# A macaron transformer block on one core: order of work in the last feed-forward layer, and the attention phase's GpSimd sums in pieces

## The chip, the core and the metric

The kernel runs on one NeuronCore of a Trainium2 chip. The metric is the time of one execution on the device, in microseconds (us). The engines of the core are called as in the profile: PE is TensorE (PEld its weight loads), DVE is VectorE, ACT is ScalarE, POOL is GpSimd and SP is SyncE, which here only issues DMAs.

## What is computed

The input `x` is 8 x 256 tokens of width 256 (8 batches of 256 rows). Three layers follow each other, each on a layer-normalised `x` and added to it:

```
x = x + 0.5 * ffn(layernorm(x))     # 64 routed experts, top 4, capacity 64, and 2 shared experts
x = x + attn(layernorm(x))          # 16 heads of 128, 4 key/value groups, 256 x 256 scores per batch and head
x = x + 0.5 * ffn(layernorm(x))     # the same ffn again
```

In `ffn` each token goes to its 4 best experts (`silu(xb @ Wg) * (xb @ Wu) @ Wd`, at most 64 tokens per expert over all 2048 tokens, in token order), and to the shared experts, whose hidden width is 512 in all.

## The kernel before

There are four phases: setup, the first ffn, attention, and the last ffn. Between two phases all engines meet. Most products are made of three matrix products of split numbers (`split_product`, lines L60 to L62: low by high, high by low, high by high). The order of work of every engine is written out by hand in Python, and semaphores join the engines.

**Attention** (`attention_phase`, L1737 on) walks over 8 batches of 16 heads in a software pipeline. In a step, PE does the transposes of the probabilities of head c+2 (L1966), the queries of head c+5, the scores of c+4, the output projection of head c (L1992) and the value product of c+1. DVE does, among others, `outputs` (L2196), `normalised` (reciprocal L2189 and the scaling of half of the probabilities, L2191), `transposed` (L2175), `queries` (L2181) and `maxima` (L2170). When the 16 heads of a batch are through, DVE adds the batch's accumulated output in PSUM to `x` (L2227), at the end of the step of head 15. The step of head 0 of the next batch then starts with `outputs`, and goes on to the moments of the finished batch for the last layer (`route_early`, L215, behind a drain). PE's first output product of a new batch waits for that addition.

POOL works beside it. For every batch it gathers 8 rows per partition of the first ffn's expert results from DRAM (`gather_rows`, L1720), weighs and sums them into `x` (`pool_combine`, L1728 to L1734), computes the normalisation of a batch (`pool_scale`, L226 to L230), adds the output bias (L1866), and scatters the finished batches' rows to the expert slots of the last layer (`pool_dispatch`, L427, 8 DMAs a batch). The dispatch of batch 6 is the last thing in the phase, that of batch 7 stands in the last phase.

**The last ffn** (`last_ffn_phase`) computes the shared experts in one round per batch and the routed experts in 16 steps of four experts ("quads"). A round b is on PE: gate and up products of half 0 of the hidden width (`pe_gate_up`), the transposes of batch b+1, gate and up of half 1, then the down products of both halves (`pe_down`, L489). ACT makes the tanh (L469). DVE makes the hidden values of a half in two instructions (`dve_hidden`, L476 and L480), the low part of the next batch's columns (`dve_lo`, L256) and adds the round's result to `x` (`dve_add`, L497). The routing of batch 7 is threaded through rounds 0 to 2: logits after round 0, `dve_choose` after round 1, `dve_place` after round 2, then the dispatch on POOL. SP loads the expert weights from the phase's start, and the slots once all rows are scattered (L593). The quads begin after `EARLY` rounds; the other rounds follow them. When the quads are done, SP loads the routed results of all 8 batches, and DVE adds them to `x` (`routed`, L1692 to L1696). `AFTER` says behind which round's hidden values which batch is added; the rest come last:

```
    EARLY = 5
    AFTER = {5: (0,), 6: (1, 2), 7: (3, 4)}
```

## Time and profile before

| | |
|---|---|
| median of 3 runs | 881.9 us (881.36 to 883.09) |
| the profiled execution | 882.18 us, of which its span (first to last instruction) 880.4 us |
| PE busy | 788.9 us (90%) |
| DVE busy | 615.6 us (70%) |
| ACT busy | 521.3 us (59%) |
| POOL busy | 335.9 us (38%) |
| mean granted TensorE clock | 0.976 of full |

Busy times are sums over the span; matmuls are pipelined and their ends are modelled, so a busy PE is not PE at its peak. A wait is put down to what released it. In the timeline, DVE instructions that follow each other at once overlap by some 0.1 us as shown.

### The profile page before, as it was taken

The page shows a single profiled execution, that of the slowest core. Times are in us where ns is not written, and L with a number is a line of the kernel's source. Part 1 is how long each engine was busy: PE and PEld are TensorE (multiplying, and loading weights), DVE is VectorE, ACT ScalarE, POOL GpSimd, SP SyncE. Part 2 cuts the span into 40 slices and gives each one's busy share as a digit, 9 for nine tenths or more (in the row PEclk, how much of TensorE's full clock was granted, in tenths as well). Part 3 has the DMA queues.
Part 4 walks back from the last instruction along what each step waited for, and adds up shares of the span by engine and source line. Part 5 has one row for each costly group of instructions (what it writes and reads, how often), then busy time and mean ns, then how long its engine had stood idle before and what let it go on. Part 6 is the DMA issues. An engine that isn't in the chain of part 4 may idle for free. (4 is left out here: it accounts for less than half of the span.)

```text
span 880.4 us, 20106 instructions
## 1 busy us (share of the span) xinstructions
PE 788.9 (90%) x6713; PEld 737.1 (84%) x6713; DVE 615.6 (70%) x1587; ACT 521.3 (59%) x1410; POOL 335.9 (38%) x404
## 2 busy tenths in 40 slices
PE   2996999967999998998998998998999968999893
PEld 2895788857998998997998998998999958888782
DVE  5674433737877878877888887888888853545467
ACT  3552544226877877876777877777777753235410
POOL 3777750444313507506416515515304030026610
PEclk9999899989999999999999999999999998999997
DMA  9570796456900101101000000000000009925475
GB/s 288 201 262 19 231 339 217 156 142 210 303 25 2 37 14 51 40 11 46 26 25 30 26 25 23 26 26 17 1 2 9 2 7 286 289 66 168 130 311 181
DMA packets 86209, 93.98 MB, mean 107 GB/s; under 512 B 6825, under 2 KB 78635, under 8 KB 85907
## 3 DMA queue, kind: packets, MB, share of 16 engines
q1 hardware_dynamic: 76688, 72.30, 25.9%
q0 software_dynamic: 9216, 20.17, 7.3%
q8 instruction: 58, 0.95, 0.4%
q14 instruction: 53, 0.43, 0.2%
q10 hardware_dynamic: 194, 0.14, 0.1%
HBM read 63.84 MB, written 38.34 MB: 116 GB/s over the span
## 5 line engine op out<-in xcount | busy, mean ns | idle before, releaser
L427 POOL DMA_INDIRECT slot_x<-all_route_xn,route_scatter_at x64 | 63.2, 987 | 241.6 <-DVE all_route_xn L418 224.6
L2069 ACT ACTIVATE attn_prob<-attn_ps_s,attn_neg_max 128x256 f32<-128x256 f32 x256 | 118.6, 470 | 41.9 <-DVE attn_neg_max L2170 41.8
L2090 ACT ACTIVATE attn_ot_hi<-attn_ps_o,all_bias 128x256 fp32r<-128x256 f32 x128 | 60.7, 474 | 68.3 <-PE attn_ps_o L62 63.4
L1966 PE MATMUL attn_ps_pt<-all_ident,attn_prob 128*128 128x128 f32 x512 | 78.2, 275 | 18.3 <-DVE attn_prob L2191 14.3
L2175 DVE TENSOR_TENSOR attn_prob_t_lo<-attn_ps_pt,attn_prob_t_hi 128x512 fp32r<-128x512 f32 x128 | 87.4, 683 | 0.4 <-ACT attn_prob_t_hi L2077 0.4
L2170 DVE TENSOR_REDUCE attn_neg_max<-attn_ps_s 128x2 f32<-128x512 f32 x128 | 87.0, 680 | 0.0
L2196 DVE SCALAR_TENSOR_TENSOR attn_ot_lo<-attn_ps_o,all_bias,attn_ot_hi 128x256 fp32r<-128x256 f32 x128 | 61.3, 479 | 35.2 <-ACT attn_ot_hi L2090 34.5
L1992 PE MATMUL attn_ps_y<-all_wo_hi,attn_ot_lo 128*128 128x256 f32 x256 | 76.0, 297 | 3.1 <-DVE attn_ot_lo L2196 3.0
L2077 ACT ACTIVATE attn_prob_t_hi<-attn_ps_pt 128x512 fp32r<-128x512 f32 x128 | 76.6, 598 | 0.3 <-PE attn_ps_pt L1966 0.3
L1966 PEld LDWEIGHTS attn_ps_pt<-all_ident,attn_prob 128*128 128x128 f32 x512 | 58.2, 141 | 21.7 <-DVE attn_prob L2191 17.2
L2191 DVE TENSOR_SCALAR attn_prob<-attn_prob,attn_row_rec 128x256 f32<-128x256 f32 x128 | 66.6, 520 | 13.6 <-issue 1.8
L60 PE MATMUL attn_ps_s<-attn_keys_hi,attn_qt_lo 128*128 128x256 f32 x256 | 73.0, 285 | 0.0
L62 PE MATMUL attn_ps_s<-attn_keys_hi,attn_qt_hi 128*128 128x256 f32 x256 | 72.9, 285 | 0.0
L61 PE MATMUL attn_ps_s<-attn_keys_lo,attn_qt_hi 128*128 128x256 f32 x256 | 72.8, 284 | 0.0
L61 PE MATMUL attn_ps_o<-attn_prob_t_lo,attn_vals_hi 128*128 128x256 f32 x256 | 72.7, 284 | 0.0
L62 PE MATMUL attn_ps_o<-attn_prob_t_hi,attn_vals_hi 128*128 128x256 f32 x256 | 72.7, 284 | 0.0
L60 PE MATMUL attn_ps_o<-attn_prob_t_hi,attn_vals_lo 128*128 128x256 f32 x256 | 72.6, 284 | 0.0
L1992 PE MATMUL attn_ps_y<-all_wo_hi,attn_ot_hi 128*128 128x256 f32 x256 | 72.5, 283 | 0.0
L1992 PE MATMUL attn_ps_y<-all_wo_lo,attn_ot_hi 128*128 128x256 f32 x256 | 72.4, 283 | 0.0
L2083 ACT ACTIVATE attn_prob<-attn_prob,attn_row_rec 128x256 f32<-128x256 f32 x128 | 67.0, 523 | 6.5 <-DVE attn_row_rec L2189 6.1
L1720 POOL DMA_INDIRECT attn_gathered<-slot_y,all_slot_at x56 | 57.4, 1025 | 29.0 <-issue 29.0
L2062 ACT ACTIVATE attn_qt_hi<-attn_ps_q,all_bias 128x256 fp32r<-128x256 f32 x128 | 62.1, 485 | 2.0 <-PE attn_ps_q L62 1.9
(378 smaller groups left out, 2613.0 us busy)
## 6 DMA issues: line engine op xcount, KB each, us to landing
routed<-all_zeros SPq DMA_DIRECT2D x4, 2048.0 KB, 15.6
experts_weights<-routed SPq DMA_DIRECT2D x8, 1024.0 KB, 13.3
slot_x<-all_zeros SPq DMA_DIRECT2D x2, 2144.0 KB, 15.0
experts_slot_in<-slot_x SPq DMA_DIRECT2D x16, 268.0 KB, 2.9
ffn_weights<-in_L_ffn_Wg SPq DMA_DIRECT2D x16, 256.0 KB, 4.5
ffn_weights<-in_L_ffn_Wu SPq DMA_DIRECT2D x16, 256.0 KB, 5.0
ffn_weights<-in_L_ffn_Wd SPq DMA_DIRECT2D x16, 256.0 KB, 6.0
slot_y<-ffn_slot_out SPq DMA_DIRECT2D x16, 256.0 KB, 5.3
```

The costliest lines, as they stand in the source:

```text
L60: pe.matmul(out, left[1], right[0], start=start, stop=False)
L61: pe.matmul(out, left[0], right[1], start=False, stop=False)
L62: return pe.matmul(out, left[0], right[0], start=False, stop=stop)
L427: pool.indirect_dma_start(self.W["slot_x"], bass.IndirectOffsetOnAxis(ap=self.scatter_at[n][:, jk:jk + 1], axis=0), self.columns.xn[n][:, ...
L1966: mm = pe.transpose(ps_pt[c % 2][:, t, j * P:(j + 1) * P], prob[c % 2][:, j, t * P:(t + 1) * P], W["ident"][:, :])
L1992: mm = pe.matmul(ps_y[:, j, :], l, r, start=(h == 0 and j == 0 and n == 0), stop=(h == H - 1 and n == 2), skip_group_check=True)
L2069: op = act.activation(prob[c % 2][:, j, :], ps_s[c % 2][:, j, :], ACT.Exp, bias=neg_max[c % 2][:, j:j + 1], accum_out=row_sum[c % 2][:, j: ...
L2077: act.activation(prob_t[c % 2][0][:, :, :], ps_pt[c % 2][:, :, :], ACT.Copy).then_inc(pt_hi, 1)
L2083: act.activation(prob[c % 2][:, 1, :], prob[c % 2][:, 1, :], ACT.Copy, scale=row_rec[c % 2][:, 1:2]).then_inc(p1_ready, 1)
L2170: dve.tensor_reduce(neg_max[c % 2][:, :], ps_s[c % 2][:, :, :], AX.X, ALU.max, negate=True).then_inc(max_ready, 1)
L2175: dve.tensor_tensor(prob_t[c % 2][1][:, :, :], ps_pt[c % 2][:, :, :], prob_t[c % 2][0][:, :, :].bitcast(F32), ALU.subtract).then_inc(pt_re ...
L2191: dve.tensor_scalar(prob[c % 2][:, 0, :], prob[c % 2][:, 0, :], row_rec[c % 2][:, 0:1], None, ALU.mult).then_inc(p0_ready, 1)
```

## The change

Seven things are done. (1) In the last ffn four rounds stand ahead of the quads and four behind them (`EARLY` 5 to 4), and the routed sums are spread over rounds 5 to 7 in twos, with batches 6 and 7 after the last round. (2) The down product of half 1 of a round moves into the next round, behind its half 0 and transposes; the round's addition to `x` moves with it. A semaphore now counts down products by halves. (3) POOL's sum of gathered rows is cut into instructions of 256 elements a partition: 8 multiplications, 4, 2 and 2 additions, in place of one each of 2048, 1024, 512 and 512; the bias addition in two. (4) The sum of batch b+3 stands right behind its gather, one turn of the loop earlier. (5) The dispatch of batch 6 moves from the end of attention into the last phase, behind the `pool_scale` of batch 7. (6) DVE's addition of the attention output to `x` moves from the end of the step of head 15 to the next step, behind its `outputs`. (7) Two small tiles of scatter indices move to the tiles that live throughout.

```diff
-        if half == 1:
-            mm.then_inc(self.y_psum, 1)
+        mm.then_inc(self.down_psum, 1)
...
-    EARLY = 5
-    AFTER = {5: (0,), 6: (1, 2), 7: (3, 4)}
+    EARLY = 4
+    AFTER = {4: (), 5: (0, 1), 6: (2, 3), 7: (4, 5)}
+    SUMMED = 6
...
                 columns1.pool_scale(pool, LAST)
+                router.pool_dispatch(pool, LAST - 1, 0)
                 router.pool_dispatch(pool, LAST, 1)
...
                     shared.pe_gate_up(pe, b, u, 0)
                     if exists(b + 1):
                         columns.pe_transposes(pe, b + 1, 1 - u)
+                    if b not in (0, EARLY):
+                        shared.pe_down(pe, b - 1, 1)
                     between()
                     shared.pe_gate_up(pe, b, u, 1)
                     late()
-                    for half in range(2):
-                        shared.pe_down(pe, b, half)
+                    shared.pe_down(pe, b, 0)
...
                     shared.dve_hidden(dve, b, 0)
                     if exists(b + 1):
                         columns.dve_lo(dve, b + 1, 1 - u)
+                    if b not in (0, EARLY):
+                        shared.dve_add(dve, b - 1)
                     between()
                     shared.dve_hidden(dve, b, 1)
                     close()
-                    shared.dve_add(dve, b)
...
-    pool.tensor_tensor(gathered[:, :, :], gathered[:, :, :], weight[:, :].unsqueeze(2).to_broadcast([P, J * K, D]), ALU.mult)
+    for jk in range(J * K):
+        pool.tensor_tensor(gathered[:, jk, :], gathered[:, jk, :], weight[:, jk:jk + 1].to_broadcast([P, D]), ALU.mult)
     pool.drain()
-    pool.tensor_tensor(rows[:, :, 0:2, :], rows[:, :, 0:2, :], rows[:, :, 2:4, :], ALU.add)
+    for k in range(K // 2):
+        for j in range(J):
+            pool.tensor_tensor(rows[:, j, k, :], rows[:, j, k, :], rows[:, j, k + K // 2, :], ALU.add)
     pool.drain()
...
                 def step(i, c):
                     if exists(i, c):
                         outputs(i, c)
+                    if c > 0 and c % H == 0:
+                        add(2 * i + c // H - 1)
...
-                    if c >= 0 and c % H == H - 1:
-                        b = 2 * i + c // H
-                        dve.wait_ge(bias_added, at(b + 1))
-                        dve.wait_ge(y_psum, at(H * (b + 1)))
-                        dve.tensor_tensor(X[:, b, :, :], ps_y[:, :, :], X[:, b, :, :], ALU.add).then_inc(x_added, 1)
```

POOL, one turn of the attention loop, before (`attn_gathered` are the gathered rows, `all_x` is `x`):

```order
L226 TENSOR_TENSOR route_scale_shift<-route_variance,all_half 128x2
L228 TENSOR_TENSOR route_scale_shift<-route_minus_mean,route_scale_shift 128x2
L230 COPY all_norm<-route_scale_shift 128x4
L1728 TENSOR_TENSOR attn_gathered<-attn_gathered,all_weight 128x2048
L1730 TENSOR_TENSOR attn_gathered<-attn_gathered 128x2x512
L1732 TENSOR_TENSOR attn_gathered<-attn_gathered 128x2x256
L1734 TENSOR_TENSOR all_x<-all_x,attn_gathered 128x512
L226 TENSOR_TENSOR attn_scale_shift<-attn_variance,all_half 128x2
L228 TENSOR_TENSOR attn_scale_shift<-attn_minus_mean,attn_scale_shift 128x2
L230 COPY attn_norm<-attn_scale_shift 128x4
L1866 TENSOR_TENSOR all_x<-all_x,all_bo 128x512
L1720 DMA attn_gathered<-slot_y,all_slot_at 128x256 x8
L427 DMA slot_x<-all_route_xn,route_scatter_at 4096x268 x8
```

The same turn after the change, with the sum now behind the next gather:

```order
L226 TENSOR_TENSOR route_scale_shift<-route_variance,all_half 128x2
L228 TENSOR_TENSOR route_scale_shift<-route_minus_mean,route_scale_shift 128x2
L230 COPY all_norm<-route_scale_shift 128x4
L226 TENSOR_TENSOR attn_scale_shift<-attn_variance,all_half 128x2
L228 TENSOR_TENSOR attn_scale_shift<-attn_minus_mean,attn_scale_shift 128x2
L230 COPY attn_norm<-attn_scale_shift 128x4
L1883 TENSOR_TENSOR all_x<-all_x,all_bo 128x256 x2
L1727 DMA attn_gathered<-slot_y,all_slot_at 128x256 x8
L1736 TENSOR_TENSOR attn_gathered<-attn_gathered,all_weight 128x256 x8
L1740 TENSOR_TENSOR attn_gathered<-attn_gathered 128x256 x4
L1743 TENSOR_TENSOR attn_gathered<-attn_gathered 128x256 x2
L1746 TENSOR_TENSOR all_x<-all_x,attn_gathered 128x256 x2
L427 DMA slot_x<-all_route_xn,all_scatter_at 4096x268 x8
```

The sum has left its place between the two normalisations, and stands between the gather and the scatter (L427), in pieces.

POOL around the start of the last phase (the branch rows are the phase's end), before:

```order
L226 TENSOR_TENSOR route_scale_shift<-route_variance,all_half 128x2
L228 TENSOR_TENSOR route_scale_shift<-route_minus_mean,route_scale_shift 128x2
L230 COPY all_norm<-route_scale_shift 128x4
L427 DMA slot_x<-all_route_xn,route_scatter_at 4096x268 x8
L1834 UNCONDITIONAL_BRANCH
L1609 UNCONDITIONAL_BRANCH
L226 TENSOR_TENSOR route_scale_shift<-route_variance,all_half 128x2
L228 TENSOR_TENSOR route_scale_shift<-route_minus_mean,route_scale_shift 128x2
L230 COPY all_norm<-route_scale_shift 128x4
L427 DMA slot_x<-all_route_xn,route_scatter_at 4096x268 x8
L623 DMA routed<-experts_slot_out,experts_row_at 8192x256 x32
```

And after the change:

```order
L226 TENSOR_TENSOR route_scale_shift<-route_variance,all_half 128x2
L228 TENSOR_TENSOR route_scale_shift<-route_minus_mean,route_scale_shift 128x2
L230 COPY all_norm<-route_scale_shift 128x4
L1847 UNCONDITIONAL_BRANCH
L1609 UNCONDITIONAL_BRANCH
L226 TENSOR_TENSOR route_scale_shift<-route_variance,all_half 128x2
L228 TENSOR_TENSOR route_scale_shift<-route_minus_mean,route_scale_shift 128x2
L230 COPY all_norm<-route_scale_shift 128x4
L427 DMA slot_x<-all_route_xn,all_scatter_at 4096x268 x16
L622 DMA routed<-experts_slot_out,experts_row_at 8192x256 x32
```

The 8 scatters of batch 6 have moved from ahead of the phase's end to behind it: 16 in a row.

DVE in the last phase, from the hidden values of the second round behind the quads (round 6 before), before:

```order
L476 SCALAR_TENSOR_TENSOR ffn_shared_tanh<-ffn_shared_tanh,ffn_ps_gate_up 128x512
L480 TENSOR_TENSOR ffn_shared_hidden<-ffn_shared_tanh,ffn_ps_gate_up 128x512
L256 TENSOR_TENSOR ffn_xt1lo<-ffn_ps_xt,ffn_xt1hi 128x512
L476 SCALAR_TENSOR_TENSOR ffn_shared_tanh<-ffn_shared_tanh,ffn_ps_gate_up 128x512
L480 TENSOR_TENSOR ffn_shared_hidden<-ffn_shared_tanh,ffn_ps_gate_up 128x512
L1692 TENSOR_TENSOR ffn_sums<-experts_weights 128x1024
L1694 TENSOR_TENSOR ffn_total<-ffn_sums 128x512
L1696 TENSOR_TENSOR all_x<-all_x,ffn_total 128x512
L1692 TENSOR_TENSOR ffn_sums<-experts_weights 128x1024
L1694 TENSOR_TENSOR ffn_total<-ffn_sums 128x512
L1696 TENSOR_TENSOR all_x<-all_x,ffn_total 128x512
```

The second round behind the quads (round 5) after the change:

```order
L476 SCALAR_TENSOR_TENSOR ffn_shared_tanh<-ffn_shared_tanh,ffn_ps_gate_up 128x512
L480 TENSOR_TENSOR ffn_shared_hidden<-ffn_shared_tanh,ffn_ps_gate_up 128x512
L256 TENSOR_TENSOR all_xt_lo<-ffn_ps_xt,all_xt_hi 128x512
L496 SCALAR_TENSOR_TENSOR all_x<-ffn_ps_y,all_x 128x512
L476 SCALAR_TENSOR_TENSOR ffn_shared_tanh<-ffn_shared_tanh,ffn_ps_gate_up 128x512
L480 TENSOR_TENSOR ffn_shared_hidden<-ffn_shared_tanh,ffn_ps_gate_up 128x512
L1697 TENSOR_TENSOR ffn_sums<-experts_weights 128x1024
L1699 TENSOR_TENSOR ffn_total<-ffn_sums 128x512
L1701 TENSOR_TENSOR all_x<-all_x,ffn_total 128x512
L1697 TENSOR_TENSOR ffn_sums<-experts_weights 128x1024
L1699 TENSOR_TENSOR ffn_total<-ffn_sums 128x512
L1701 TENSOR_TENSOR all_x<-all_x,ffn_total 128x512
```

Before, one batch had been added in the round ahead of it; now the first two are added here, and the round's addition (L497, now L496) stands inside the next round.

## Rows read from the trace of the kernel before

**Rows 1.** Page, its list of DMA issues: KB each, median us to landing.

```profile
experts_slot_in<-slot_x SPq DMA_DIRECT2D x16, 268.0 KB, 2.9
```

**Rows 2.** Groups by line: busy us, mean ns of one, idle before.

```profile
L2191 DVE TENSOR_SCALAR attn_prob<-attn_prob,attn_row_rec 128x256 f32<-128x256 f32 x128 | 66.6, 520 | 13.6 <-issue 1.8
...
L1728 POOL TENSOR_TENSOR attn_gathered<-attn_gathered,all_weight 128x2048 f32<-128x2048 f32 x7 | 25.2, 3601 | 3.5 <-DMA attn_gathered<-slot_y,all_slot_at 3.5
L1730 POOL TENSOR_TENSOR attn_gathered<-attn_gathered 128x1024 f32<-128x1024 f32 x7 | 16.6, 2376 | 1.0
```

**Rows 3.** Timeline of POOL and DVE, second batch's sum: start, duration (us), instruction.

```profile
279.21 3.60 POOL L1728 TENSOR_TENSOR attn_gathered<-attn_gathered,all_weight 128x2048 f32<-128x2048 f32 x1
...
280.81 2.14 DVE L2191 TENSOR_SCALAR attn_prob<-attn_prob,attn_row_rec 128x256 f32<-128x256 f32 x1
...
285.90 1.01 DVE L2191 TENSOR_SCALAR attn_prob<-attn_prob,attn_row_rec 128x256 f32<-128x256 f32 x1
```

**Rows 4.** Waits of PE, 240 to 722 us: total us, times, longest.

```profile
PE attn_ps_pt L1966 <- DVE attn_prob L2191: 10.5, 11, 1.6
...
PE attn_ps_q L60 <- DVE attn_qt_lo L2181: 3.9, 13, 0.3
```

**Rows 5.** Timeline of PE, during the first batch's sum; idle before it in brackets.

```profile
207.27 0.66 PE L1966 MATMUL attn_ps_pt<-all_ident,attn_prob 128*128 128x128 f32 x4 [3.03 <-DVE attn_prob L2191]
```

**Rows 6.** Windows: busy of each engine, then the granted clock (PEclk).

```profile
200.00:220.00 20.00, 15.85 (x118) 15.08 (x118) 14.78 (x28) 12.91 (x40) 8.53 (x4) 0.91 0.62 206
410.00:430.00 20.00, 18.14 (x137) 17.50 (x136) 16.89 (x36) 14.01 (x41) 10.69 (x10) 0.91 0.01 1
720.00:740.00 20.00, 13.53 (x80) 12.10 (x78) 6.25 (x17) 5.91 (x12) 4.85 (x7) 0.83 0.68 190
```

**Rows 7.** Timeline of DVE and POOL, later in a batch.

```profile
316.55 0.48 DVE L2196 SCALAR_TENSOR_TENSOR attn_ot_lo<-attn_ps_o,all_bias,attn_ot_hi 128x256 fp32r<-128x256 f32 x1 [0.48 <-ACT attn_ot_hi L2090]
...
331.97 1.02 POOL L427 DMA_INDIRECT slot_x<-all_route_xn,route_scatter_at  x1 [23.09 <-DVE all_route_xn L418]
```

**Rows 8.** Timeline of ACT and DVE at the start of a batch.

```profile
271.36 0.48 ACT L2090 ACTIVATE attn_ot_hi<-attn_ps_o,all_bias 128x256 fp32r<-128x256 f32 x1 [0.76 <-PE attn_ps_o L62]
...
272.10 0.47 DVE L2196 SCALAR_TENSOR_TENSOR attn_ot_lo<-attn_ps_o,all_bias,attn_ot_hi 128x256 fp32r<-128x256 f32 x1
...
272.96 0.75 DVE L215 BATCH_NORM_STATS2 route_stats<-all_x 128x6 f32 x2 [0.39 <-issue]
```

**Rows 9.** Timeline of DVE and POOL at the end of attention.

```profile
722.34 0.69 DVE L2227 TENSOR_TENSOR all_x<-attn_ps_y,all_x 128x512 f32<-128x512 f32 x1 [1.14 <-PE attn_ps_y L1992]
...
723.70 0.97 POOL L427 DMA_INDIRECT slot_x<-all_route_xn,route_scatter_at  x1 [0.30 <-issue]
```

**Rows 10.** Timeline of DVE, PE and SP, last phase up to the quads.

```profile
737.22 0.69 DVE L480 TENSOR_TENSOR ffn_shared_hidden<-ffn_shared_tanh,ffn_ps_gate_up 128x512 f32<-128x512 f32 x1
...
740.60 0.68 DVE L256 TENSOR_TENSOR route_xt_lo<-ffn_ps_t,route_xt_hi 128x512 fp32r<-128x512 f32 x1
...
763.84 0.69 DVE L497 SCALAR_TENSOR_TENSOR all_x<-ffn_ps_y,all_x 128x512 f32<-128x512 f32 x1 [2.08 <-PE ffn_ps_y L489]
...
771.93 1.99 PE L489 MATMUL ffn_ps_y<-all_shared_down,ffn_shared_hidden 128*128 128x256 f32 x8 [0.45 <-DVE ffn_shared_hidden L480]
...
779.47 20.38 SPq L593 DMA_DIRECT2D experts_slot_in<-slot_x  x8
...
784.11 0.62 PE L645 MATMUL ffn_ps_xt<-all_ident,experts_slot_in 128*128 128x128 f32 x4
```

**Rows 11.** Timeline of PE and DVE behind the quads.

```profile
834.91 0.39 PE L60 MATMUL ffn_ps_gate_up<-ffn_xt1hi,all_gate_lo 128*128 128x256 f32 x1 [1.76 <-ACT experts_slot_out L714]
...
853.54 1.22 DVE L1692 TENSOR_TENSOR ffn_sums<-experts_weights 128x1024 f32<-128x1024 f32 x1
...
869.47 1.22 DVE L1692 TENSOR_TENSOR ffn_sums<-experts_weights 128x1024 f32<-128x1024 f32 x1
...
877.23 0.69 DVE L1696 TENSOR_TENSOR all_x<-all_x,ffn_total 128x512 f32<-128x512 f32 x1
```

More of the change, by code:

```diff
@@ L1641, in _ @@
                     round_(b, b % 2)
+                shared.pe_down(pe, LAST, 1)
             @block.scalar
@@ L1712, in _ @@
                     round_(b, b % 2, close=lambda: [routed(r) for r in AFTER[b]])
-                for b in range(EARLY, NB):
+                shared.dve_add(dve, LAST)
+                for b in range(SUMMED, NB):
                     routed(b)
@@ L2266, in macaron @@
             "norm1": m.sb("norm1", [P, NB, 2, J]),
+            "scatter_at": [m.sb(f"scatter_at{n}", [P, J * K], U32) for n in range(2)],
             "passed_pe": m.sem("passed_pe"),
```

46 lines of the change are left out of this document (30 added, 16 removed).

## The prediction, made before the changed kernel had run

> **What bounds the kernel now.** I read the slices of the page, then the windows and the waits of PE, then the timeline. For most of the span PE is the bound: in the attention phase it is busy all but some 20 us of 480. So I look there only at what PE waits for. The end of the kernel is another matter: from 845.8 us DVE works almost without a pause until 877.9 us, while PE has done its last product at about 865 us, so the tail is DVE's.
>
> In attention the longest idle times of PE come from one DVE instruction, the scaling of half of the probabilities (L2191), which the transposes need. PE waited for it 10.5 us in 11 waits, up to 1.6 us, and 3.9 us in 13 waits for the queries that follow it on DVE [rows 4]. The instruction takes 0.35 us when it is alone, but 0.52 us in the mean of 128, 21.8 us too much in all [rows 2]. The timeline says when: in the sum of the second batch, POOL multiplies 2048 elements in 3.60 us, until 282.81, and the L2191 that began at 280.81 ended at 282.95. The next long one began at 285.90 and took 1.01 us, until 0.15 us past the end of a POOL addition [rows 3]. All twelve L2191 over 0.37 us from 226 us on lie in a sum, two per sum. The second costs PE nothing (there is slack of 0.6 us or more), the first costs 0.93 to 1.62 us and, just behind it, 0.34 us for the queries.
>
> **POOL's pieces (3, 4).** Six sums in the loop: the first waits are 0.93, 1.62, 1.52, 1.63, 1.60 and 1.61 us, sum 8.9 us (10.5 less five waits of 0.2 to 0.4 us at batch starts, [rows 4]), and six times 0.335 us behind them, 2.0 us: 10.9 us. A piece of 256 elements takes an eighth of 3.60 us to a quarter of 2.38 us [rows 2], plus a start cost: 0.5 to 0.75 us. An L2191 that meets one waits at most that. The sum now falls later in the batch, between the gather's end at about 309 us and the scatter at 331.97, a gap of 23.09 us on POOL [rows 7]; 16 pieces take 10.5 to 12 us, so the scatter, behind the new wait for the gather on POOL, is not late even if the gather needs 6 us to land. In that stretch DVE is idle 0.48 us before L2196 [rows 7] and as much again before the reciprocal, in each step, more than a piece. I take the 10.9 us as gained whole; the bounds are 10.9 and, with three collisions of 0.3 us on the path in each of six sums, 5.5.
>
> The first batch's sum falls on the phase's start, where the steps are a chain with no slack: PE waited 3.03 us [rows 5], of which some 0.8 us are the usual wait there. Pieces leave some delay: gain 2.3 us (0.5 to 3).
>
> The clock: in 200 to 220 and in 410 to 430 us the granted clock was 0.91 of full [rows 6], that is half of full for 3.6 us each, at 1.2 of 2.4 GHz, after waits of that kind (and, in the second, after the pause at the loop's end). At half clock PE does half its work, so 1.8 us are lost each. Like waits elsewhere left it at full, so I take 2.2 us (0 to 3.6).
>
> **The moved addition (6).** It costs the same 0.6 us of DVE, in another place. Now it starts at once while ACT still makes the high output part, 271.36 to 271.84; `outputs` follows at 272.10, and the moments 0.86 us later, behind the drain [rows 8]. Moved, `outputs` can start at 271.90, the addition at 272.30, and the moments, which now wait for an instruction of 0.69 us (the same addition stands in [rows 9]) instead of 0.47, at 273.37: 0.4 us late. At the batch starts PE already waits for DVE, so this lands on PE: five starts of seven, 2.0 us lost. At the two starts behind the loop's branch DVE waited for ACT anyway. Bounds 0 and 2.9.
>
> **The end of attention (5).** DVE ended at 723.03, POOL's last scatter at 724.67 [rows 9]. Without it the phase ends 1.6 us earlier. The 8 scatters move behind the `pool_scale` of batch 7; POOL is then idle until the last dispatch, and 10.3 us fit in front of it. Gain 1.6 us.
>
> **The last phase up to the quads (1, 2).** Before, PE came to the quads at 784.11 with the slots just there: SP issued them at 779.47 [rows 10]. With a round less PE comes about 14 us sooner, so the slots now decide, and they hang on the routing of batch 7. Its columns' low part starts right behind the hidden values of 737.22 (0.6 us), at 737.83, and not at 740.60 behind the down products and the addition [rows 10]: 2.8 us sooner. Up to the second half of round 2, PE has one half down product more in its way than before (1.65 us), but three pauses less (0.7 us for hidden values as at 771.93, [rows 10], and two of 0.3 in front of the routing's products): nearly even. `dve_place` then no longer stands behind the addition at 763.84, which had waited 2.08 us [rows 10]: 2.8 us sooner. Together 5.2 us (I add the rest of the pauses and the extra product: -2.8 + 1.65 - 1.4 - 2.8). The slots are issued 5.2 us sooner and land 2.9 us [rows 1] to 3.6 us later, and PE starts 6.2 to 6.9 us sooner: 6.5 us gained.
>
> PE is then idle for some 7 us before the quads. At the phase's start a pause of 5 us left the clock of 720 to 740 us at 0.83 [rows 6], half for 6.8 us, 4 of them in work. At the quads' start part of that time is latency, so I charge 1.5 us (0 to 2.5).
>
> **Behind the quads (1, 2).** PE starts at 834.91, and DVE ended its last sum at 877.23 + 0.69, 43.0 us later [rows 11]. The same stretch after the change: DVE comes out of the second round's hidden values 0.9 us sooner than 853.54 - 834.91 = 18.6 us, at 17.7. Then it has all eight sums to do, 2.82 us each (three from 869.47 to 877.92, [rows 11]), 22.6 us, the hidden values of two rounds (5.5), one low part and three additions (2.4), and one wait of 0.9 for PE in the last round: 31.4 us. It ends at 49.1, 6.2 us later (5.4 to 7).
>
> **Sum.** -10.9 - 2.3 - 2.2 + 2.0 - 1.6 - 6.5 + 1.5 + 6.2 = -13.8 us. The profiled execution took 882.2 us, 0.3 above the median; so 868.4 in its terms, and I say 868.3. The small tiles (7) cost nothing. The last ffn alone (-6.5 + 1.5 + 6.2) gains nothing: the gain is attention's.
>
> **Rivals.** *The pieces don't free DVE.* Pieces of one kind follow each other without a drain, and no row shows DVE getting in between two such large POOL instructions: both long L2191 ended where POOL drained [rows 3]. If a run of pieces counts as one, the eight multiplications last 4 us or more, longer than the step, so one L2191 always meets them and waits 2 us in the mean, less 0.9 of slack, and another meets the additions. Then attention gains nothing, and the other terms without the clock are +2.0 - 1.6 - 6.5 + 1.5 + 6.2 = +1.6: 883.8, slower. It decides from where PE waits about 1.6 us a sum again; up to 890 if the L2191 falls on a run's start.
> The Trainium skill (GPSIMD Engine Reference, 2.1 Instruction dispatch) speaks for this rival: it says that a GpSimd core goes on to the next instruction when its own share is done, with no barrier between instructions. Against it the skill (SBUF — State Buffer, Who interferes with whom) has DVE and GpSimd take a shared port pair by instruction, each for its whole length, by which a waiting DVE gets in after one piece and the sum above stands.
>
> *A partial gain*: collisions of pieces in the loaded steps reach PE, the lower bounds of attention and clock: -5.5 - 0.5 + 2.9 - 1.6 - 5.5 + 2.5 + 7 = -0.7, and halfway to the forecast 875.
>
> *The tail ends sooner*: one sum less stands behind the last addition. If the tail were bound by its last piece alone, it would gain 2.8 us and not lose 6.2: 859.5. Against it, DVE is packed from 853.54 on [rows 11], and a round more is behind the quads.
>
> **Chances.** Forecast 0.68 (864 to 873 its own range), partial gain 0.13, pieces don't free DVE 0.12, better than 864 0.07. Range 862 to 879: it leaves out the second rival's slow end and the short tail. A difference of 0.2% (1.8 us) is about what can be told from none here. Faster 0.86, same 0.05, slower 0.09.
>
> **What would show it.** L2191 at most 1.1 us long, its mean near 0.37 us; no PE waits over 1 us for it from 226 us on; moments at batch starts 0.4 us behind; the phase's end at about DVE's last addition; PE idle some 7 us before the first slot transposes and the clock half behind them; DVE unbroken over the last 31 us, and PE's start of the shared rounds 49 us before its end. The prediction is wrong if long L2191 stay, or if the slots come later than 5 us sooner, since each us there is a us of the end.

## The result, and the profile of the changed kernel

The changed kernel takes 875.3 us (median of 4 runs, 873.8 to 877.9) against 882.5 us for the kernel before (4 runs, 881.4 to 884.1): ratio 0.9924, 95% interval 0.9895 to 0.9952. It is faster by 7.2 us, where 13.8 us had been forecast. A later measurement of the same program gave 874.8 us, ratio 0.9904 (0.9880 to 0.9928).

The profiled execution of it is the longest of the four: 877.9 us, span 876.2 us. Two rows of PE in each trace cut the span in three: the first product of attention and the first product of the last phase. Of the kernel before (start, duration, instruction, in brackets the idle time ahead of it):

```profile
188.54 0.36 PE L60 MATMUL attn_ps_s<-all_xt_hi,all_wk_lo 128*128 128x256 f32 x1 [2.89 <-issue]
...
727.58 0.55 PE L60 MATMUL ffn_ps_gate_up<-all_xt_hi,all_gate_lo 128*128 128x256 f32 x1 [5.34 <-DVEq L452]
```

and of the changed kernel, with its quads' first transposes, the shared rounds behind the quads, and below them DVE's first and last instruction of the sums in the tail:

```profile
192.41 0.55 PE L60 MATMUL attn_ps_s<-all_xt_hi,all_wk_lo 128*128 128x256 f32 x1 [2.89 <-issue]
...
719.26 0.36 PE L60 MATMUL ffn_ps_gate_up<-all_xt_hi,all_gate_lo 128*128 128x256 f32 x1 [2.17 <-DVEq L452]
...
768.97 1.10 PE L644 MATMUL ffn_ps_xt<-all_ident,experts_slot_in 128*128 128x128 f32 x4 [5.92 <-issue]
...
822.34 0.58 PE L60 MATMUL ffn_ps_gate_up<-all_xt_hi,all_gate_lo 128*128 128x256 f32 x1 [1.77 <-ACT experts_slot_out L713]
...
841.84 1.22 DVE L1697 TENSOR_TENSOR ffn_sums<-experts_weights 128x1024 f32<-128x1024 f32 x1
...
872.98 0.69 DVE L1701 TENSOR_TENSOR all_x<-all_x,ffn_total 128x512 f32<-128x512 f32 x1
```

- Ahead of attention, where the change does nothing, the changed kernel's profiled execution is 3.9 us later. That is chance: in the 19 other profiled executions of this study attention began between 187.95 and 192.89 us.
- Attention: 719.26 - 192.41 = 526.9 us, before 539.0: 12.1 us gained. The forecast's terms for it add up to 15.0.
- The last phase to the end of the span: 156.9 us, before 152.8: 4.1 us lost. The forecast's terms add up to 1.2. The quads begin 49.7 us into it (before 56.5), take 53.4 us to the shared rounds (before 50.8), and 53.9 us follow (before 45.5).

So each half came out 2.9 us worse than forecast. First attention: groups by line, 226 to 715 us, answering to [rows 2], and PE's waits of the same stretch, answering to [rows 4].

```profile
L2208 DVE TENSOR_SCALAR attn_prob<-attn_prob,attn_row_rec 128x256 f32<-128x256 f32 x122 | 46.5, 381 | 13.0 <-issue 1.8
L1736 POOL TENSOR_TENSOR attn_gathered<-attn_gathered,all_weight 128x256 f32<-128x256 f32 x48 | 28.1, 618 | 11.6 <-DMA attn_gathered<-slot_y,all_slot_at 11.6
L1740 POOL TENSOR_TENSOR attn_gathered<-attn_gathered 128x256 f32<-128x256 f32 x24 | 17.1, 743 | 4.2 <-issue 4.0
```

```profile
PE attn_ps_pt L1983 <- issue: 4.3, 2, 2.2
PE attn_ps_q L60 <- DVE attn_qt_lo L2198: 2.8, 11, 0.3
PE attn_ps_y L2009 <- DVE all_x L2220: 2.2, 2, 1.7
...
PE attn_ps_pt L1983 <- DVE attn_prob L2208: 1.6, 5, 0.3
PE attn_ps_prep L247 <- ACT attn_xn L238: 1.6, 1, 1.6
```

The scaling of the probabilities (now L2208) lasts 0.38 us in the mean, where it took 0.50 in the same stretch (0.52 over all 128), and never over 0.80 us. PE waits for it 1.6 us in 5 waits, not 10.5 in 11. Two waits are new: 2.2 us for the moved addition, and 1.6 us for the normalised rows of the second batch. The first stands at the loop's turn, DVE at the first of the two:

```profile
401.90 0.67 DVE L2187 TENSOR_REDUCE attn_neg_max<-attn_ps_s 128x2 f32<-128x512 f32 x1
407.05 0.48 DVE L2213 SCALAR_TENSOR_TENSOR attn_ot_lo<-attn_ps_o,all_bias,attn_ot_hi 128x256 fp32r<-128x256 f32 x1 [4.48 <-issue]
407.45 0.68 DVE L2220 TENSOR_TENSOR all_x<-attn_ps_y,all_x 128x512 f32 x1
```

DVE does nothing for 4.48 us between the last instruction of the loop's body and the first of the next turn, and the releaser is "issue": it waits for no semaphore. The same pause at the second turn is 4.35 us. In the kernel before they were 1.52 and 1.27 us, spent waiting for ScalarE. PE's own pause there (2.20 and 2.11 us) is followed by 1.66 and 0.53 us for the addition, and by a lower clock than before: 0.78 of full in 400 to 410 us (before 0.83), and 0.83 in 530 to 540 (before 1.00).

In the last phase the clock is the other difference. Windows of 5 us, the granted clock (0.74, 0.58, 0.70) behind POOL's busy time; the first two hold the quads' start, the third that of the shared rounds:

```profile
765.00:770.00 5.00, 1.03 (x5) 0.89 (x6) 0.00 (x0) 0.00 (x0) 0.00 (x0) 0.74 0.56 159
770.00:775.00 5.00, 5.00 (x70) 4.60 (x70) 0.86 (x3) 1.50 (x4) 0.00 (x0) 0.58 0.20 69
...
820.00:825.00 5.00, 3.23 (x15) 2.83 (x14) 1.03 (x6) 1.68 (x4) 3.30 (x5) 0.70 0.23 80
```

### The profile page after: what moved, and what is told of

It is laid out like the page before. It is cut to its first block and busy times, and to the rows that moved or that the text cites. A ratio compares the mean times of both kernels' runs of the same rounds, so it can differ in the third digit from the quotient of the medians.

```text
span 876.2 us, 20199 instructions
## 1 busy us (share of the span) xinstructions
PE 793.4 (91%) x6713; PEld 744.4 (85%) x6713; DVE 600.3 (69%) x1587; ACT 520.7 (59%) x1410; POOL 347.1 (40%) x496
## 5 line engine op out<-in xcount | busy, mean ns | idle before, releaser
L427 POOL DMA_INDIRECT slot_x<-all_route_xn,all_scatter_at x64 | 62.9, 983 | 123.6 <-DVE all_route_xn L418 105.8
L2213 DVE SCALAR_TENSOR_TENSOR attn_ot_lo<-attn_ps_o,all_bias,attn_ot_hi 128x256 fp32r<-128x256 f32 x128 | 61.4, 479 | 42.4 <-ACT attn_ot_hi L2107 32.5
L1727 POOL DMA_INDIRECT attn_gathered<-slot_y,all_slot_at x56 | 57.3, 1024 | 25.5 <-issue 25.5
L2198 DVE SCALAR_TENSOR_TENSOR attn_qt_lo<-attn_ps_q,all_bias,attn_qt_hi 128x256 fp32r<-128x256 f32 x128 | 60.6, 474 | 1.6 <-ACT attn_qt_hi L2079 1.6
## 6 DMA issues: line engine op xcount, KB each, us to landing
experts_weights<-routed SPq DMA_DIRECT2D x8, 1024.0 KB, 12.1
```

Source lines behind the costliest of these rows:

```text
L427: pool.indirect_dma_start(self.W["slot_x"], bass.IndirectOffsetOnAxis(ap=self.scatter_at[n][:, jk:jk + 1], axis=0), self.columns.xn[n][:, ...
```

## The experiments

Eighteen runs. The table (without five that are told further down) has the median, the ratio to the kernel before with its interval, and of the profiled execution: attention, then in the last phase the time to the quads, the quads, and the rest up to the span's end (us).

| kernel | median | ratio | attention | to quads | quads | rest |
|---|---|---|---|---|---|---|
| before | 882.5 | | 539.0 | 56.5 | 50.8 | 45.5 |
| changed | 875.3 | 0.9924 (0.9895-0.9952) | 526.9 | 49.7 | 53.4 | 53.9 |
| changed_again | 874.8 | 0.9904 (0.9880-0.9928) | 526.9 | 49.8 | 53.2 | 53.8 |
| pieces_only | 892.5 | 1.0106 (1.0082-1.0131) | 547.8 | | | |
| whole_sums | 886.4 | 1.0024 (0.9997-1.0050) | 537.5 | 49.6 | 53.4 | 53.9 |
| last_ffn_only | 887.8 | 1.0054 (1.0037-1.0072) | 536.6 | 50.2 | 53.4 | 53.9 |
| add_back | 870.7 | 0.9853 (0.9829-0.9876) | 522.8 | 50.9 | 54.5 | 52.5 |
| add_before_branch | 869.8 | 0.9849 (0.9827-0.9870) | 523.1 | 49.6 | 52.3 | 52.5 |
| tiny_before_branch | 876.2 | 0.9916 (0.9889-0.9943) | 527.1 | 49.6 | 54.0 | 52.4 |
| tiny_before_loop | 872.5 | 0.9881 (0.9853-0.9909) | 523.7 | 49.5 | 54.1 | 52.4 |
| five_early | 869.5 | 0.9828 (0.9803-0.9853) | 526.9 | 53.2 | 50.9 | 46.1 |
| filled_gap | 873.9 | 0.9890 (0.9869-0.9911) | 525.7 | 49.6 | 51.8 | 54.0 |
| dispatch_back | 879.5 | 0.9950 (0.9929-0.9971) | 529.3 | 49.5 | 54.7 | 54.0 |
| best | 866.0 | 0.9800 (0.9774-0.9826) | 522.2 | 54.2 | 50.9 | 49.4 |
| both_back | 863.3 | 0.9764 (0.9737-0.9792) | 522.0 | 54.5 | 51.0 | 45.9 |

**POOL's sum: its pieces and its place.** One kernel with the pieces at the old place, and one with whole sums at the new place:

```
 pieces_only (against before): pool_combine and add_bias as in the changed kernel, nothing else
 whole_sums (against the changed kernel):
-    for jk in range(J * K):
-        pool.tensor_tensor(gathered[:, jk, :], gathered[:, jk, :], weight[:, jk:jk + 1].to_broadcast([P, D]), ALU.mult)
+    pool.tensor_tensor(gathered[:, :, :], gathered[:, :, :], weight[:, :].unsqueeze(2).to_broadcast([P, J * K, D]), ALU.mult)
     (the additions and add_bias likewise)
```

> The kernel before with part (3) alone: POOL's sum and bias addition in pieces, their place in the program as before. By the theory that the length of one POOL instruction is what held DVE, and so PE, nothing else of the change is needed for it: the three attention terms of the forecast without the moved addition, 10.9 + 2.3 + 2.2 = 15.4 us, come off, so about 867 us against 882.5, with no scaling of the probabilities over 0.9 us and PE's waits for it under 2 us in all. The rival is that the later place of the sum (part 4) did it, since here the pieces fall into the first steps of a batch, where PE has no slack: then each of six sums keeps about 1 us of waits, 16 pieces of 0.4 to 0.7 us colliding, and it comes to 873 us or more. From the attention products' first to the first product of the last phase it should last 523.6 us by the first, 529 or more by the second (539.0 before).

> The changed kernel with part (3) alone undone: POOL's sum is again four whole instructions (2048, 1024, 512, 512 elements) and the bias addition one, but the sum stands behind its gather, in the middle of the batch (part 4). With the kernel before, the pieces alone and the changed kernel it completes a square. By the theory that the pieces are needed to let DVE in, a scaling of the probabilities that meets a whole instruction still takes up to 2.5 us, and PE loses about 1 us at each of six sums in spite of the slack: attention lasts 5 to 9 us longer than in the changed kernel (526.9), total 880 to 884 us. By the rival that the place is all, since with the sum off the batch's first steps nobody is in a hurry, it lasts the same 527 us, total 875 us.

Neither alone gains anything. The pieces at the old place make the kernel 9.4 us slower than before (892.5 against 883.0 on the same chip), by a way that neither theory had named. DVE and POOL of that kernel, in the sum that begins at 347.43 us:

```profile
347.43 4.67 POOL L1729 TENSOR_TENSOR attn_gathered<-attn_gathered,all_weight 128x256 f32<-128x256 f32 x8
...
354.44 0.47 DVE L2203 SCALAR_TENSOR_TENSOR attn_ot_lo<-attn_ps_o,all_bias,attn_ot_hi 128x256 fp32r<-128x256 f32 x1
...
356.78 1.41 POOL L1739 TENSOR_TENSOR all_x<-all_x,attn_gathered 128x256 f32<-128x256 f32 x2
358.47 0.75 DVE L215 BATCH_NORM_STATS2 attn_stats<-all_x 128x6 f32 x2 [3.55 <-POOL all_x L1739]
```

The scaling does get in between two pieces (at most 0.80 us in that trace too), so the rival of the prediction by which a run of pieces counts as one is refuted. The Trainium skill (SBUF — State Buffer, Who interferes with whom) has the port pair taken for a whole instruction at a time, and by that these 0.80 us agree. What is lost is elsewhere. The sum in pieces lasts 10.8 us (347.43 to 358.19) and whole 9.0 (344.86 to 353.84). Before, POOL held DVE up so long that DVE came to the moments of the next batch, which need the sum, at 355.06, after its end. Now DVE comes there at 354.9, finds the sum unfinished, and stands still for 3.55 us; behind the moments in its queue are the probabilities of the running batch, and PE waits 2.80 us for them. The six such waits add up to 16.2 us. Attention is 8.8 us longer than before: 4.6 us of it is idle time of PE (37.6 us, before 33.0), and 4.2 us a longer busy time for the same products (510.2, before 506.0), mainly by the granted clock, which was half for some 36 us and before for 17.

With whole sums at the new place attention takes 537.5 us: the sum is early enough, but each instruction still blocks the scaling, PE waiting up to 2.49 us. Both together: 526.9. The pieces are worth 10.7 us, given the place. Only 4.3 of these are idle time of PE (26.6 to 22.3 us); the other 6.4 are busy time (510.9 to 504.5), again mainly the clock.

**The turn of the loop.**

```
 add_back: part (6) undone
 add_before_branch (against the changed kernel):
-                    if c > 0 and c % H == 0:
+                    if c > H and c % H == 0:
                         add(2 * i + c // H - 1)
...
-                    if isinstance(i, int) and TWO * i + c == HEADS - 1:
-                        add(NB - 1)
+                    if c in (H - 1, H + TWO - 1) or isinstance(i, int) and TWO * i + c == HEADS - 1:
+                        add(2 * i + c // H)
```

> The changed kernel with part (6) alone undone: the addition to x stands again at the end of the step of head 15, so also ahead of the loop's branch. Theory of the turn: in the changed kernel DVE pauses 4.48 and 4.35 us at the loop's two back branches (it was 1.52 and 1.27 us, waiting for ScalarE), and these two pauses with the half clock behind them cost some 2 us each. Undone, the pauses are 1.5 us or less, and the kernel takes 871 to 872 us against 875.3. Rival, that the moved addition is late at every batch start as forecast (0.4 us at five of seven) and the pauses are by chance of where the code lies: then the pauses may stay, and the time is 873 to 875.

> The changed kernel, with the addition moved as there, but not across the loop's branch: at the three ends of a stretch that lie just ahead of a branch (into the loop, and back twice) it stands in front of it, as before the change; inside the loop it stands behind outputs. It tells the branch from the move. By the theory of the turn both pauses are 1.5 us or less and the time is that of the kernel with the addition back, 871 to 872 us, within 0.5 us. If the move itself were the cost (0.4 us at each start inside the loop), it lies 1 us or more above that kernel. If the pauses come from where the code lies and not from what stands ahead of the branch, one of the two kernels keeps pauses of over 4 us.

Both end it: pauses of 1.46 and 1.28 us in the one, 1.42 and 1.28 in the other, attention 522.8 and 523.1 us. The two are within what can be told apart, so the move itself costs nothing at the batch starts inside the loop; the loss was at the turns. But both kernels also have one instruction more ahead of the loop than the changed one. The next two separate that:

```
 tiny_before_branch: in step, at the end of the body of the loop
+                    if c == H + TWO - 1:
+                        dve.memset(W["tiny"][:, :], 0.0)
 tiny_before_loop: ahead of walk(dve, step)
+                dve.memset(W["tiny"][:, :], 0.0)
```

> The changed kernel with one more DVE instruction, a memset of one element a partition, as the last of the loop's body, ahead of its back branch; nothing else differs. DVE's pauses at the two turns were 4.48 and 4.35 us in the changed kernel, 1.3 to 1.5 us where the addition stood there. If any last instruction (or the shift of the branch by one place) does it, they are 1.5 us and the time is 871 us. If the addition does it by its length or by its place in front of the branch's fetch, they stay at over 4 us, and the time is 875.

> The changed kernel with the same tiny memset just ahead of the loop instead of at its end. It shifts the loop's first instruction and its branch by one place, to where they were in the kernel before, and leaves the loop's body as it is in the changed kernel. If the pauses of 4.4 us come from where the code lies, they are 1.5 us or less here, and the time is 871 us. If they come from what stands ahead of the branch, they stay at 4.4 us and the time is 875.

The instruction ahead of the branch changes nothing (4.34 and 4.03 us, 876.2 us). The same instruction ahead of the loop shortens the pauses to 1.98 and 1.82 us, now spent waiting for ScalarE, and the kernel by 2.8 us. Nothing about the work differs; only the place of the loop in the program has moved by one. DVE's first instruction of the turn in each:

```profile
406.45 0.48 DVE L2213 SCALAR_TENSOR_TENSOR attn_ot_lo<-attn_ps_o,all_bias,attn_ot_hi 128x256 fp32r<-128x256 f32 x1 [4.34 <-issue]
```

```profile
404.90 0.48 DVE L2213 SCALAR_TENSOR_TENSOR attn_ot_lo<-attn_ps_o,all_bias,attn_ot_hi 128x256 fp32r<-128x256 f32 x1 [1.98 <-ACT attn_ot_hi L2107]
```

More memsets at the same place (4, 20, 64, 127, 128, each on its own column) show the rule. The last three were run once each.

> The changed kernel with four tiny memsets of DVE ahead of the attention loop, where one shortened DVE's pauses at the turns from 4.4 to 1.9 us. If the place of the loop's first instruction matters by a boundary that one instruction was enough to pass, four keep the pauses at 2 us or less (872.5 us, as with one); if one place was lucky, they are 4 us or more again (875).

> The changed kernel with twenty tiny memsets of DVE ahead of its attention loop. With none DVE's pauses at the turns were 4.4 us, with one 1.9, with four 2.0 to 2.1. If the pause depends on the place of the loop's start by a period of up to about twenty instructions, it is over 4 us again here; if one boundary was passed, it stays at 2 us. Time 875 or 872.5 us, plus up to 1.2 us for the memsets themselves at the head of attention.

> The same with 64 tiny memsets. By blocks of 128 the loop then begins in a block's middle: the pauses are 2 us. By blocks of 64 or less they would be over 4 us, as with none.

> The same with 127 tiny memsets, one place ahead of where the loop began in the changed kernel, modulo 128. By blocks of 128: over 4 us if the last two places of a block, or more, are bad; 2 us if only the one is. Without blocks of 128 it is 2 us.

> The changed kernel with 128 tiny memsets of DVE ahead of its attention loop (two bytes a partition each; they take some 8 us once, so the total says nothing). Read are DVE's two pauses at the turns. If instructions come in blocks of 128 and the pause is long when the loop begins at a block's end, the place is the same as with none: over 4 us again, with five transfers of instructions on queue 14 around the turn. If the long pause came from a boundary passed once, or from chance, it is 2 us as with 1, 4 and 20.

| memsets ahead of the loop | 0 | 1 | 4 | 20 | 64 | 127 | 128 |
|---|---|---|---|---|---|---|---|
| pause ahead of L2213, us | 4.48, 4.35 | 1.98, 1.82 | 2.12, 2.00 | 2.10, 2.14 | 2.05, 1.76 | 2.12, 1.81 | 4.54, 4.00 |
| total, us | 875.3 | 872.5 | 872.7 | 872.7 | 870.0 | 873.1 | 876.1 |

The totals of 127 and 128 hold some 3 us of memsets at the head of attention. With 128 the long pause is back, and with 64 it is not, so the place repeats after 128 instructions and not after 64. With 127 the first instruction of the turn comes in time and the pause has moved behind it (2.18 us at the first turn, 2.05 at the second). DVE of that kernel:

```profile
402.08 0.48 DVE L2213 SCALAR_TENSOR_TENSOR attn_ot_lo<-attn_ps_o,all_bias,attn_ot_hi 128x256 fp32r<-128x256 f32 x1 [2.12 <-ACT attn_ot_hi L2107]
404.74 0.69 DVE L2220 TENSOR_TENSOR all_x<-attn_ps_y,all_x 128x512 f32 x1 [2.18 <-issue]
```

The transfers of instructions fit. Around the first turn (396 to 412 us) the trace of the changed kernel has five on the queue whose transfers are of 8 KB (0.45 MB in 55 over the span), that of the kernel before four; packets and MB, changed kernel first:

```profile
q14 instruction: 5, 0.04, 0.9%
```

```profile
q14 instruction: 4, 0.03, 0.8%
```

All twenty profiled kernels agree, at both turns: from 10 us ahead of the turn's first DVE instruction (with 127 memsets, its second) to 5 us behind it, the nine with a long or a moved pause have five such transfers, the eleven others four.

What is shown is the period of 128, the step of one instruction, and the extra transfer. The reading that fits all of them, which no run shows directly: DVE's instructions come in blocks of 128, a jump back has the target's block fetched, and where the body begins in the last place of a block, the next block is fetched only then, some 2.5 us later (4.4 less 1.9). The Trainium skill (Advanced Engine Details and Errata, ISA Cache) says that the instruction cache has only two lines, and gives 256 instructions to a line of 16 KB. That there are so few agrees with transfers at every turn; its 256 does not agree for DVE, where the measured period is 128, half of it as 8 KB is half of 16.

**The last phase.** First the last ffn's parts without attention's, then part (1) alone undone:

```
 last_ffn_only: parts (1), (2), (7), the rest as before
 five_early (against the changed kernel):
-    EARLY = 4
-    AFTER = {4: (), 5: (0, 1), 6: (2, 3), 7: (4, 5)}
-    SUMMED = 6
+    EARLY = 5
+    AFTER = {5: (0,), 6: (1, 2), 7: (3, 4)}
+    SUMMED = 5
```

> The kernel before with parts (1), (2) and (7) alone: four shared rounds on either side of the quads, down products interleaved, attention untouched. The forecast made this part -6.5 + 1.5 + 6.2 = +1.2 us, so 883.7 us against 882.5. What the changed kernel's trace shows instead is +4.1 us from the phase's first product (6.8 earlier at the quads, quads 2.6 longer, 8.4 more from the shared rounds' start to the end), with half clock at the quads' start and again at the shared rounds' start: by that 886.6 us. If the larger tail was an accident of that one execution, it is 884 or less.

> The changed kernel with part (1) alone undone: five shared rounds ahead of the quads and three behind, with the sums after them as before the change; the down products stay interleaved (2). By the trace of the changed kernel PE idles 5.9 us ahead of the quads and then runs 5.5 us at half clock, and DVE, not PE, bounds the end. So the fifth round (some 10.3 us of PE) fills the idle time and costs 4.4 us at the quads' start, the quads take 50.8 us and not 53.4, and the stretch from the shared rounds' start to the end is 45.5 us or less (before the change) instead of 53.9: the last phase 150.5 us instead of 156.9, the total 869 us against 875.3. The forecast's own terms make it +6.5 - 1.5 - 6.2 = -1.2 less the 2.2 us gained by (2) alone at the same place: 872 us or more. If it is not faster than the changed kernel, the idle time at the quads was worth its price.

The last ffn's part costs 4.8 us by itself (887.8 against 883.0), near what the trace had said. And part (1) is what costs: with the fifth round ahead of the quads again, and the interleaving (2) kept, the kernel is 5.8 us faster than the changed one. That round fills the idle time, so that the quads start only 3.5 us later; the quads, at full clock, take back 2.5 of these, and the rest of the phase is 46.1 us, not 53.9.

```
 filled_gap, ahead of experts.pe_steps(pe):
+                for n in range(44):
+                    pe.matmul(shared.ps_gu[:, 2, 0, :], W["gate"][0][:, 0, 0:P], columns.xt[0][0][:, 0, :],
+                              start=True, stop=True, skip_group_check=True)
```

> The changed kernel with 44 products that nobody reads (128 by 256, some 0.12 us each, 5.2 us) on PE in the 5.9 us in which it waits for the slots ahead of the quads; nothing else differs. If the 2.6 us by which the quads grew are the half clock behind that pause, the clock stays full there, the quads take 50.8 to 51.5 us from the first transposes and not 53.4, and the time is 872.7 us against 875.3. If they come from the slots' transfers, which now reach PE just in time, they stay at 53 us and the time at 875 or above.

PE's pause ahead of the quads shrinks to the last wait, for the slots, and the quads to 51.8 us. The first transposes, here and in the changed kernel, at nearly the same time in the phase (49.6 and 49.7 us) and lasting 0.74 against 1.10 us:

```profile
766.31 0.74 PE L644 MATMUL ffn_ps_xt<-all_ident,experts_slot_in 128*128 128x128 f32 x4 [0.59 <-DMA experts_slot_in<-slot_x]
```

The granted clock is 1.00 over all of the quads. So by these two traces some 1.6 of the 2.6 us were the clock; of the 1.0 that is left, the wait for the last hidden values (1.0 us, before 0.43) is about half. Without the filling the quads varied from 51.7 to 54.7 us: in the two longest (add_back, dispatch_back) PE also waits 1.4 and 1.8 us inside them for slots that land late, and in the shortest (tiny_64) the clock fell only to 0.71, not 0.50, in their first 5 us. The median is 0.9 to 1.5 us lower, not 2.6, and the intervals of the ratios overlap, so that the gain of the whole kernel is not clear of noise.

```
 dispatch_back: router.pool_dispatch(pool, NB - 2, 0) again at the end of attention
```

> The changed kernel with part (5) alone undone: the dispatch of batch 6 ends the attention phase again. The forecast gave the move 1.6 us. The traces show more: PE's pause at the start of the last phase is 2.17 us in the changed kernel and 5.34 before, and the clock behind it stayed full (before 0.83 in 20 us, some 2 us of work). So undone it costs 3.2 us and 1.5 to 2 for the clock: 880 us against 875.3. By the forecast's term alone it is 877. If POOL's scatters are then late for the last phase's slots instead, it is 881 or more.

It costs 4.4 us by the medians (879.5 against 875.1, the mean of the changed kernel's two), 3.2 us by the ratios. PE's first product of the last phase waits 5.37 us again and not 2.17. The clock is no part of it, though it had been expected to be: in the 20 us from the phase's first product it is 0.92 with the dispatch back, 0.91 in the changed kernel and 0.90 before. What lies beyond the 3.2 us of the pause is in part the 1.8 us for late slots named above.

**Taking back what lost.**

```
 best: add_before_branch, with
+    EARLY = 5
+    AFTER = {5: (0, 1), 6: (2, 3), 7: (4, 5)}
 both_back: add_before_branch, with EARLY, AFTER and SUMMED of five_early
 changed_again: the changed kernel
```

> The changed kernel with two things taken back: five rounds ahead of the quads again (the sums behind rounds 5 to 7 in twos, so that DVE's pause of 1.58 us in the second round behind the quads is filled), and the addition to x ahead of the loop's branch. From 869.8 us with the addition there and 5.8 us for the fifth early round (875.3 to 869.5), less 1.5 us of the pause: 862.5 us, between 861.5 and 864.5. If the two gains overlap, or the second sum behind round 5 waits for its rows to land, 865 us or more.

> The changed kernel with five early rounds and one sum behind the first late round, as in the run with five early rounds, and with the addition ahead of the loop's branch. If the two gains add, 869.8 - 5.8 = 864.0 us, and 1.5 to 2 us below the kernel that had two sums behind round 5 (866.0), whose second sum waited for its rows; the last phase takes 150 us and attention 523. If the second sum was not what cost there, it is 866 again.

> The changed kernel itself. Its pauses at the turns are again 4.3 to 4.5 us if they belong to the program, and attention lasts 526.9 us within 0.5; the first product of attention, at 192.4 us in the first profiled execution and at 188.5 before, comes at 189 to 192 us if that part is chance; the median is 875 us within 1. If the first execution was unusual in its pauses, they are under 2 us here and attention lasts 523 us.

The first missed its 861.5 to 864.5 us and came out as its alternative had it: the second sum behind round 5 waits for its rows, and the next round's hidden values stand behind it on DVE, so that PE waits too:

```profile
831.40 1.23 DVE L1697 TENSOR_TENSOR ffn_sums<-experts_weights 128x1024 f32<-128x1024 f32 x1 [1.27 <-DMA experts_weights<-routed]
...
837.04 1.19 PE L489 MATMUL ffn_ps_y<-all_shared_down,ffn_shared_hidden 128*128 128x256 f32 x2 [4.57 <-DVE all_x L496]
```

With one sum behind that round it is 863.3 us: both gains add up, 5.5 us for the addition and 5.8 for the round. That is the fastest kernel here, 2.4% below the kernel before (ratio 0.9764, 0.9737 to 0.9792) and 12 us below the changed one. The changed kernel's second profile has pauses of 4.37 and 4.29 us and attention of 526.9 us: they belong to the program.

## Why the prediction was right in its direction and wrong in its size

In its order:

- **POOL's pieces (3, 4), -10.9 us.** Confirmed, with a size of -10.0: PE's waits for the probabilities fell by 8.9 us (10.5 to 1.6), those for the queries by 1.1 (3.9 to 2.8), not by 2.0. It took pieces and place as one; that the pieces alone would cost 9.4 us it did not see. The rival by which a run of pieces holds DVE for its whole length did not come about.
- **The first batch, -2.3 us.** Missed, about 0. In place of 3.03 us [rows 5] PE waits 1.13 and 0.54 us there (and 1.95 in last_ffn_only, whose attention is that of before, so 3.03 was a long one). But part (4) puts eight gathers ahead of the second batch's norms on POOL, and PE waits 1.55 us at 237.55 for the rows that they normalise. POOL makes the first instruction of the norm when DVE's moments are there, at 232.49 us, and then pauses 2.55 us with "issue" as the releaser, at a drain, where it had 0.14 before. It is not the place in the program, as DVE's pause is: in the changed kernel and twelve others with the same norms the second instruction starts 6.3 to 7.0 us behind the last gather, whether the moments came 1.9 or 3.7 us behind it. In the three where they came 6.1 us or more behind it (64, 127 and 128 memsets) the pause is 0.81 us, and PE does not wait there. So it is the distance to the gathers that counts; how they hold the drain back, no run shows.
- **The clock, -2.2 us.** Partly: 1.00 in 200 to 220 us, 0.94 in 410 to 430, both 0.91 before [rows 6]; but 0.78 and 0.83 at the turns (400 to 410, 530 to 540), where it was 0.83 and 1.00. Over all of attention PE's busy time for the same 4024 products fell from 506.0 to 504.5 us, so the clock gave 1.5 us at most.
- **The moved addition (6), +2.0 us.** Here the prediction went wrong in attention. Inside the loop it costs nothing that the runs can tell (523.1 us with it moved there, 522.8 with it back). At the two turns, which the prediction set at nothing because DVE waited for ScalarE there anyway, it costs 3.8 us of attention (526.9 against 523.1; 2.0 of it idle time of PE, 1.8 busy time, the clock). Most of it is not the addition's own (with one memset ahead of the loop, and the addition still moved, attention is 523.7 us): it had stood as the one instruction more ahead of the loop, and without it the loop's first instructions lie at the bad place, by the reading above a block's end. The trace of before could not show that; the order of instructions could have shown that the loop's start had moved by one.
- **The end of attention (5), -1.6 us.** Under-estimated: PE's pause fell by 3.2 us (5.34 to 2.17). The clock was no part of it: counted from the phase's first product, its first 20 us are at 0.91, before at 0.90. Undone it costs 3.2 us by the ratios, 4.4 by the medians.
- **Up to the quads (1, 2), -6.5 us.** Right: 56.5 to 49.7 is -6.8, and the slots were issued 5.0 us sooner in the phase, with 5.2 forecast (the terms as written add up to 5.35).
- **The clock at the quads, +1.5 us.** Too small, and just past its bound of 2.5: the quads took 2.6 us more, and in the mean 2.5 (0.9 to 3.9) over the 14 profiled executions with four early rounds and the gap unfilled. By the filled gap the clock is some 1.6 of it, much as charged; the other 1.0 are waits inside the quads, for hidden values and for slots, which no term held. The granted clock was half for 6.8 us (2.6 in 765 to 770 and 4.2 in 770 to 775), 5.2 of them behind the quads' start; the 5.5 of an expectation above was a misreading.
- **Behind the quads (1, 2), +6.2 us.** +6.9 to +7.0 at full clock (52.4 or 52.5 us in the five kernels where it stayed 1.00, 45.5 before), +8.4 in the profiled execution, where the shared rounds too begin with some 3 us of half clock (0.70 in 820 to 825 us, 1.5 us lost), which no term held. The other eight kernels with four early rounds and that lower clock, and the one with the filled gap, take 53.7 to 54.0. DVE was the bound as said: unbroken from 841.84 to 873.67 but for one wait of 1.19 us, 31.8 us against 31.4 forecast.

In the trace -10.0 + 0 + 3.8 - 3.2 makes -9.4 of attention's -12.1. By another cut of the same stretch PE's idle time fell from 33.0 to 22.3 us, by 10.7, and its busy time by the other 1.5. Chance is in it too: the attention of before, unchanged, took 536.6 us in last_ffn_only, 2.4 less than in its own profile. The last phase is -6.8 + 2.6 + 8.4 = +4.2. The sum's sign held.

The size failed in four steps, each 1.1 to 2.3 us to the bad. "At the two starts behind the loop's branch DVE waited for ACT anyway" failed in its mechanism: +3.8 us and not +2.0, and not at the five starts where it was looked for. The gain of the first batch, -2.3, came to nothing, since the gathers that (4) puts ahead of the second batch's norms took it back. The quads were charged 1.5 for the clock alone and grew by 2.6, since PE then also waited inside them. And no term held the half clock of the shared rounds behind the quads: +8.4 and not +6.2. Against them stands one to the good, (5), by 1.6. That the sum came as near as it did is in part this cancelling. That the last ffn alone would cost 1.2 us was too kind: it lost 4 to 5. All of that is the round moved behind the quads, since with five early rounds and the interleaving the last phase takes 150.1 us, 2.7 less than before.

## What to carry to other kernels

Cutting a blocking instruction into pieces made the whole longer (9.0 to 10.8 us here); ask which in-order queue waits for its end, and move it earlier in the same step, or the pieces lose more than they free. Work moved from ahead of a point to behind it gains only the idle time that it doesn't open: the fifth round would have hidden in PE's 5.9 us but for 3.5, and behind the quads it stood in DVE's tail. After any edit ahead of or inside a loop compare the pauses at its back branch: a pause with "issue" as releaser, longer on one engine than on the others, may go away with one instruction more ahead of the loop, as here.

## What the runs showed of the hardware

- DVE's pause at a loop's turn depends on the loop's place in the program, with a period of 128 instructions: 4.0 to 4.6 us at the bad place, 1.3 to 2.1 us elsewhere, with one more 8 KB transfer of instructions at each turn in the first case. One memset ahead of the loop ends it. That instructions come in blocks of 128, and a second one is fetched, is the reading that fits.
- Behind the first batch's eight gathers POOL started what stands behind its next drain 6.3 to 7.0 us after the last of them in thirteen kernels.
- A PE pause of 5.9 us ahead of the quads ends with 1.6 us at half clock, and 5.2 us more of it follow; with products that nobody reads in its place the clock stayed full, and the quads were 1.6 us shorter in the one trace of it.
- Eight POOL pieces of 256 elements take 4.67 us where one instruction of 2048 took 3.60; four take 2.83 where one of 1024 took 2.38.
